# Reciprocals through ScalarE's DMA queue, and the first rows of x loaded as float32 and cast on chip

### Which function is being tuned?

```python
# x: 8 x 2048 x 2048, float32; one batch element per core
qkv = x @ Wqkv.T + b          # 16 query heads of 128, ONE key head, ONE value head
ctx = softmax(causal(q k^T / sqrt(128))) @ v
x   = layernorm(x + ctx @ out_w.T + out_b)
fused = x @ (Wa * col_scale)  # 16 heads of q, k, v; the last 8 columns of q and k
                              # are swapped per head where w_rec > 0.1
ctx = softmax(causal(Q K^T / sqrt(128))) @ V
x   = layernorm(x + ctx @ Wp)
```

### What was edited?

The stores and loads of the reciprocals (`rr`, `rb`) move from SP's queue to ScalarE's, in ScalarE's program order: a tick's `rb` ahead of its other work, its `rr` behind it. A tick's `rb` comes at least 5 us of modelled time after `rr`, where it was 6 (blocks under 56) or 3.5. The first window of x is no longer cast by GpSimd's DMAs: eight float32 loads go out on SP's and ScalarE's queues in turn, and VectorE (even) and ScalarE (odd) cast them. The loads of the second, third and fourth window of x, the order of the filling projections and some other ticks shift.

```diff
     if w == 1:
-        share = [0, 3, 3, 3, 3, 4, 0, 0]
-        out = {0: queries_of(7, 1), 6: [("K", 0, 2), ("V", 0, 2)]}.get(p, [])
-        later = queries_of(0, 2) + queries_of(2, 2) if p == 6 else queries_of(1, 2) + queries_of(3, 2)
+        share = [0, 2, 3, 4, 4, 3, 0, 0]
+        out = {0: queries_of(7, 1), 1: [("K", 0, 2), ("V", 0, 2)]}.get(p, [])
+        later = queries_of(0, 2) + queries_of(1, 2) if p == 6 else queries_of(2, 2)
...
-        first = {0: queries_of(4, 2), 1: queries_of(5, 2), 2: queries_of(6, 2), 3: queries_of(7, 2),
-                 6: [("K", 0, 3), ("V", 0, 3)] + queries_of(0, 3),
-                 7: queries_of(1, 3) + queries_of(2, 3)}.get(p, [])
+        first = {0: queries_of(3, 2) + [("K", 0, 3), ("V", 0, 3)], 1: queries_of(4, 2), 2: queries_of(5, 2),
+                 3: queries_of(6, 2), 4: queries_of(7, 2), 6: queries_of(0, 3) + queries_of(1, 3),
+                 7: queries_of(2, 3)}.get(p, [])
...
-        TICKS[_at + (4 if _u >= 8 else 1)].tags.insert(0, ("spread", _u + 1))
+        TICKS[_at + (1 if _u < 8 else 4 if _u < 16 else 6)].tags.insert(0, ("spread", _u + 1))
...
-    do(max(_i + 1, at_time(start(_i) + (6.0 if _n < 56 else 3.5))), ("rb", _n))
-    NORM_TICK[_n] = at_time(start(_i) + (16.0 if _n < 56 else 11.0))
+    do(max(_i + 1, at_time(start(_i) + 5.0)), ("rb", _n))
+    NORM_TICK[_n] = at_time(start(_i) + (16.0 if _n < 56 else 12.0 if _n < NB1 else 10.0 if _n >= NB - 4 else 14.0))
...
-            do(MID0 + 11, ("weights", _l))
+            do(MID0 + 8, ("weights", _l))
...
-    do(sb_tick(9 + _i, 3), ("x", 2, _i))
-    do(sb_tick(14 + _i, 3), ("x", 3, _i))
+    do(sb_tick([6, 7, 7, 8][_i], [2, 0, 2, 1][_i]), ("x", 2, _i))
+    do(sb_tick(10 + _i, 3), ("x", 3, _i))
...
-        do(GROUP_TICK[("v", H - 1, _e)] + 1, ("wp", _e, _i))
+        do(GROUP_TICK[("v", H - 1, _e)] + 1 + _i, ("wp", _e, _i))
...
-        do(HEAD_TICK[0] - 1, ("blend", 1))
+        do(HEAD_TICK[0] - 4, ("blend", 1))
...
                     if kind in ("K", "V", "Q"):
-                        seen.wait_ge(x_in[group[2]][c // 4], 16)
+                        if group[2] == 0:
+                            seen.wait_ge(x_cast[c // 2 % 2], c // 4 + 1)
+                        else:
+                            seen.wait_ge(x_in[group[2]][c // 4], 16)
...
+                for i in range(1, 8, 2):                      # ScalarE
+                    s.dma_start(xf[i][:, :].rearrange("p (c s) -> p c s", c=2),
+                                xT_d[0, :, 2 * i:2 * i + 2, :]).then_inc(xf_in[i], 16)
+                for i in range(1, 8, 2):
+                    seen.wait_ge(xf_in[i], 16)
+                    s.copy(xw[0][:, i * 1024:(i + 1) * 1024], xf[i][:, :]).then_inc(x_cast[1], 1)
...
                 for tick in TICKS:
                     waiting, older, evicted = older, evicted, []
+                    for what in tick.todo:
+                        if what[0] == "rb":
+                            load_sums(what[1])
...
                         square(gi)
+                    for what in tick.todo:
+                        if what[0] == "rr":
+                            store_sums(what[1])
...
-                load_weights(LOADS[0])
-                for i in range(4):
-                    load_x(0, i)
-                for load in LOADS[1:4]:
+                for load in LOADS[0:4]:
                     load_weights(load)
```

More of the change, by code:

```diff
@@ L546, in build_program @@
     wo = [slot(f"wo{e}", 5 + e) for e in range(4)]
+    xf = [at(f"xf{i}", [128, 1024], F32, A0 + 5 * SLOT + 4096 * i) for i in range(8)]
     WS0 = A0 + 4 * SLOT
@@ L586, in build_program @@
         bo_in = sem("bo_in")
+        xf_in = [sem(f"xf_in{i}") for i in range(8)]
+        x_cast = [sem("x_cast_even"), sem("x_cast_odd")]
         wo_in = [sem(f"wo_in{i}") for i in range(4)]
@@ L858, in square, with store_sums, load_sums @@
                                  accum_out=zsq4[b % 4][:, ew:ew + 1]).then_inc(square_done, 1)
+                def store_sums(n):
+                    seen.wait_ge(misc_out, MISC_NO[("rowsum", n)])
+                    s.dma_start(rr_d[n, :].rearrange("(b j) -> b j", b=16),
+                                recip[n % 2][:, :]).then_inc(rec_out[n % 2], 16)
+                def load_sums(n):
+                    seen.wait_ge(rec_out[n % 2], 16 * (n // 2 + 1))
+                    if n >= N_RB:
+                        seen.wait_ge(norm_done, n - N_RB + 1)
+                    s.dma_start(rb[n % N_RB][:, :],
+                                rr_d[n:n + 1, :].broadcast_to([128, 512])).then_inc(rec_in[n % N_RB], 16)
+                for i in range(1, 8, 2):
[4 more added lines that the diff above has]
+                    s.copy(xw[0][:, i * 1024:(i + 1) * 1024], xf[i][:, :]).then_inc(x_cast[1], 1)
                 seen.wait_ge(const_ok, 3)
@@ L1030, in _ @@
                 v.memset(mhalf[:, :], -0.5).then_inc(const_ok, 1)
+                for i in range(0, 8, 2):
+                    seen.wait_ge(xf_in[i], 16)
+                    v.tensor_copy(xw[0][:, i * 1024:(i + 1) * 1024], xf[i][:, :]).then_inc(x_cast[0], 1)
                 seen.wait_ge(bias_in, 16)
@@ L1136, in load_wo @@
                 def load_wo(e, i):
+                    for k in range(2):
+                        seen.wait_ge(x_cast[k], 4)
                     p.dma_start(wo[e][:, i * 2048:(i + 1) * 2048],
@@ L1186, in _ @@
                 seen = Once(y)
[L1188 to L1198, removed]
                 def turn_values(group):
@@ L1251, in turn @@
                                 transpose=True).then_inc(turned[j % 4], 16)
+                for i in range(0, 8, 2):
+                    y.dma_start(xf[i][:, :].rearrange("p (c s) -> p c s", c=2),
+                                xT_d[0, :, 2 * i:2 * i + 2, :]).then_inc(xf_in[i], 16)
                 y.dma_start(bqk[:, :], bqk_d[:, :]).then_inc(bias_in, 16)
@@ L1257, in _ @@
                     for what in tick.todo:
[L1258 to L1262, removed]
+                        if what[0] == "vturn":
                             turn_values(what[1])
```

### Where does the old version spend its time?

The page is one execution under the profiler, slowest core; times in us unless marked ns, Lnnn a source line. Parts: engine busy times, 40 slices in busy tenths (PEclk is TensorE's granted clock), DMA queues, the critical chain, the costliest instruction groups (busy, mean ns, idle before and its releaser), DMA issues.

```text
span 2030.2 us, 29599 instructions; the slowest of 8 cores (2007.1 to 2030.2 us)
## 1 busy us (share of the span) xinstructions
PE 1908.2 (94%) x9069; PEld 870.6 (43%) x9252; DVE 1037.9 (51%) x1641; ACT 935.2 (46%) x1260; POOL 419.0 (21%) x526
## 2 busy tenths in 40 slices
PE   6997988999999799989999999999999999899996
PEld 2443443444444344434444444444444444344442
DVE  0323773778798787334454444444444445443332
ACT  1333543656677563134445554545455545532221
POOL 1233332222322112011121122111211221210000
PEclk9998998999999999999999999999999999999998
DMA  9798769847853836563223223323222232853342
GB/s 149 128 156 139 158 145 172 142 104 150 155 95 63 107 91 184 107 141 56 56 49 61 53 53 63 57 54 53 51 60 54 52 63 51 168 143 148 146 164 86
DMA packets 126937, 209.33 MB, mean 103 GB/s; under 512 B 80576, under 2 KB 80576, under 8 KB 118464
## 3 DMA queue, kind: packets, MB, share of 16 engines
q0 software_dynamic: 24192, 88.09, 26.9%
q1 hardware_dynamic: 102592, 119.33, 22.8%
HBM read 227.57 MB, written 42.21 MB: 133 GB/s over the span
## 4 chain that ended last, share of the span: by engine, by line
PE 80%; DMA 10%; issue 3%; DVE 3%; POOL 2%; ACT 1%; SPq 1%; another core or an unknown queue 0%; DVEq 0%; ACTq 0%; POOLq 0%
PE pj L699 60%; PE s_ps L712 9%; PE c_ps L725 9%; DMA rr_res<-recip 3%; DMA rb<-rr_res 3%; DMA xw<-xT 2%; DMA xb_res<-z 1%; PE misc L761 1%; DVE acc L944 1%; DMA ws<-wq 1%; PE misc L745 1%; DVE z L1009 0%; POOL ctx L1102 0%; POOL small L1109 0%; DVE acc L923 0%
## 5 line engine op out<-in xcount | busy, mean ns | idle before, releaser
L839 ACT ACTIVATE pt<-s_ps,mbias 128x1024 bf16<-128x1024 f32 (+1 forms) x608 | 621.0, 1026 | 430.3 <-PE s_ps L712 408.5
L699 PE MATMUL pj<-x2T,ws 128*128 128x512 bf16 x3008 | 711.3, 381 | 10.6 <-DVE ws L1028 5.7
L699 PEld LDWEIGHTS pj<-x2T,ws 128*128 128x128 bf16 x3072 | 293.4, 98 | 345.8 <-issue 17.8
L725 PE MATMUL c_ps<-pt,v 128*128 128x512 bf16 (+3 forms) x1171 | 329.2, 360 | 25.9 <-POOL pt L1080 19.1
L699 PE MATMUL pj<-xw,ws 128*128 128x512 bf16 x1126 | 283.3, 392 | 35.7 <-DMA xw<-xT 19.8
L944 DVE TENSOR_TENSOR acc<-acc,pt 128x1024 f32<-128x1024 f32 x216 | 270.9, 1254 | 29.5 <-ACT pt L839 21.1
L699 PE MATMUL pj<-wo,ctx 128*128 128x512 bf16 x1001 | 248.2, 384 | 4.0 <-POOL ctx L1102 1.9
L699 PE MATMUL pj<-wp,ctx 128*128 128x512 bf16 x1003 | 223.8, 382 | 5.6 <-POOL ctx L1102 4.7
L1102 POOL TENSOR_TENSOR ctx<-cf,rb 128x512 bf16<-128x512 f32 x128 | 171.8, 1343 | 156.5 <-DMA rb<-rr_res 155.9
L899 DVE RECIPROCAL recip<-misc 16x32 f32<-16x32 f32 x128 | 44.0, 344 | 306.7 <-PE misc L761 291.7
L699 PEld LDWEIGHTS pj<-xw,ws 128*128 128x128 bf16 x1152 | 111.5, 100 | 168.6 <-issue 53.6
(11 more groups left out here) (68 smaller groups left out, 1033.4 us busy)
## 6 DMA issues: line engine op xcount, KB each, us to landing
rb<-rr_res SPq DMA_DIRECT2D x128, 256.0 KB, 4.1
ws<-wq POOLq DMA_DIRECT2D x56, 512.0 KB, 9.2
z<-x SPq DMA_DIRECT2D x16, 1024.0 KB, 6.6
x_res<-z SPq DMA_DIRECT2D x16, 1024.0 KB, 4.9
ws<-wqk POOLq DMA_DIRECT2D x32, 512.0 KB, 5.7
z<-x_res SPq DMA_DIRECT2D x16, 1024.0 KB, 4.9
out<-z SPq DMA_DIRECT2D x16, 1024.0 KB, 3.9
xw<-xT POOLq DMA_DIRECT2D x16, 512.0 KB, 14.9
```

The lines of the kernel that those rows point to most:

```text
L699: ins = t.matmul(pj[gi % 2][:, :], lhs, rhs, start=(c == 0), stop=(c == NCH - 1))
L725: ins = t.matmul(c_ps[:, q0:q0 + n], vb[:, c * 128:(c + 1) * 128], pt[g % N_PT][:, o:o + n], start=(st.first and m == 0), stop=(st.last an ...
L839: s.activation(pt[g % N_PT][:, 0:o + n], s_ps[g % 2][:, 0:o + n], AF.Exp, bias=mbias[sid % 4][:, :]).then_inc(exp_done, 1)
```

### What were the times without the change?

| | |
|---|---|
| median of 3 runs | 2033.96 us (2023.21 to 2095.26) |
| profiled execution | 2031.69 us, slowest core's span 2030.2 us |
| spans of the 8 cores | 2007.1 to 2030.2 us |
| TensorE busy | 1908.2 us (94%) |
| VectorE, ScalarE, GpSimd busy | 1037.9, 935.2, 419.0 us |
| mean granted TensorE clock, by core | 0.979 to 0.985 |

### What was expected?

TensorE was taken to bound the kernel, with its idle time and lowered clock to be won. Queueing 30, blend 5 and start 4, less 4 for ScalarE, gave 35 us: 1999 us predicted, range 1970 to 2032.

### What happened to the run time?

New time over old: 1.0267, so slower.

The changed kernel is slower: 2085.4 us median of 4 runs (2081.03 to 2173.52), beside 2033.05 us for the kernel before. The ratio is 1.0267, 95% interval 1.021 to 1.0323.

What follows compares the result with a forecast made beforehand.

Steps and rivals of the forecast that it cites:

- The queueing: Reciprocals' DMAs stand in SP's queue behind megabyte loads and transposes; a queue of their own should win 30 us.
- The 53 us that I had seen: TensorE's idle time and lowered clock around the late reciprocals, about 53 us in three stretches, of which 30 was counted.
- the lowered clock: TensorE's granted clock falls to 0.89, 0.93 and 0.90 around the late reciprocals, worth 5.5, 3.5 and 10 us.
- the three stretches: Places around late reciprocals where TensorE idles 10.8, 6.7 and 17.0 us; the middle is DMA-full, the last has VectorE busy.
- ScalarE's cost: 256 DMA issues and waits for reciprocals and `rr` landing hold up exponentials; 46% busy, two steps ahead: 4 us off.
- The way to the other side: ScalarE stalls behind VectorE's late reciprocals, 1 us at half of 128 blocks: near 2065 us; slower by over 2%: 0.09.
- The start: First window of x no longer waits behind GpSimd's issues but shares DMA engines with six weight loads: 4 us gain.
- The blend: TensorE's single 5.7 us wait for blended weights should go with the earlier blend: 5 us gain.

### Why was the prediction wrong?

The prediction was 1999 us, 35 us faster; measured was 2085.4 us, a ratio of 1.0267. The main cause is that ScalarE, which computes the exponentials, now stands in its program order until a stored reciprocal has landed in DRAM, because the load that reads it back is issued from there. ScalarE waits 110.2 us for that (mean of the cores, none before), and TensorE waits 45.7 us for ScalarE (1.5 before). With the load alone put back on SP, TensorE's waits for ScalarE fell to 3.0 us and the kernel took 2045.93 us, ratio 1.0101; with the queue move alone made to the kernel before, TensorE waited 31.5 us for ScalarE and the kernel took 2063.13 us, ratio 1.0189 (1.0119 to 1.0258). The step of the prediction that failed is the 4 us taken off for ScalarE: it measured some 43 us. The gain from the new queue was put at 30 us and measured some 18, and some 20 us lost to a new order of the projections were not in the sum. As an estimate, 43 and 20 less 18 are 45 of the 52 us that the kernel lost.

**The queueing (30 us of gain): the reading held for the longest stores, the size did not.** I took it that the reciprocals were late because they stood in SP's queue behind megabyte loads and transposes, and that a queue of their own would end that. For the longest stores this is shown. With the rest of the change in place, from 47 to 250 us, the longest 2 KB store took 24.2 us to land with both DMAs on SP, behind the 1 MB load of `bo`, and 8.8 us with the stores alone on ScalarE's queue (means over the cores), while the DMA engines were no less full (a share of 0.84 and 0.87). With the loads on ScalarE's queue as well it took 14.2 us. The median hardly moved: 6.5 us on SP, 5.8 us with the stores alone on ScalarE, 6.1 us with both there. From 820 to 1700 us, at a share near 0.3 for most of the time, the longest landing of either DMA was 5.8 us on the slowest core of the changed kernel; so full engines and full queues go together here, and the median is not taken apart further. The Trainium skill, "DMA: Bandwidth & Descriptors", section "Issuing engines are not separate DMA queues", says that DMAs started by ScalarE, SyncE or GpSimd run on the same 16 DMA engines and interleave; the medians agree, with 6.5 and 5.8 us from either queue, and the longest landings, 24.2 and 8.8 us, show beside it that a large DMA ahead on the same queue still counts.

What landing sooner was worth is another matter. TensorE's waits for everything but ScalarE fell from 97.4 to 79.0 us when the move was made with the rest of the change in place, and from 84.9 to 65.7 us when it was made alone (means over the cores): 18 to 19 us, not 30. The 53 us that I had seen were too many, too: I charged the lowered clock to all of the 200 us of the three stretches (19 us), and TensorE was busy in 165.45 of them, which by the same rule gives an estimate of 15.6.

**ScalarE's cost (4 us): the mechanism was named, its size was off by a factor of ten.** TensorE's waits for ScalarE are 45.7 us, and 3.1 us with both DMAs back on SP; made alone in the kernel before, the move raised them from 1.5 to 31.5 us. I reasoned with averages: 46% busy, two steps ahead. Exponentials started 2.5 to 4.5 us apart around the stall at 195 us, and the store takes 6 us and up to 15 to land there, while the load comes 5 us of modelled time after the store. A store slower than that can hold the next exponential, or the key or query that TensorE needs. One store took 15 us, held an exponential for 11.83 us and TensorE for 9.65 us.

**The way to the other side: right engine, wrong releaser.** I saw the stalls coming from VectorE's late reciprocals, to end near 2065 us. ScalarE's waits for VectorE's reciprocal were 15.9 us before and 13.2 us after (mean of the cores); the wait for the landing, 110.2 us, did it. With the stores on ScalarE, their wait for VectorE included, and the loads on SP the kernel took 2045.93 us, beside 2045.7 us with both on SP.

**What the move did give: waits for masks.** GpSimd masks the probabilities in the same order in which it multiplies with the reciprocals. With both DMAs on SP and the rest of the change in place, TensorE waited 26.6 us for late masks in layer 1; with both on ScalarE 7.3 us. So 19 us went from these waits and 43 us (45.7 less 3.1) were paid. Not all of the 19 need be a faster reciprocal: GpSimd stood 172.8 us for the loaded reciprocals with both on SP and 77.7 us with both on ScalarE, but its waits for exponentials ahead of those masks rose from 219.9 to 293.3 us, so part of what it waited for has only changed its name; the runs do not take the two apart. All waits of TensorE together went from 100.5 to 124.7 us, and its mean granted clock from 0.9784 to 0.9756 (0.0028 of 2063 us is about 6 us). These 24 us and the estimate of 6 us make up the difference between the mean spans of the two kernels (2033.3 and 2063.0 us).

**The start (4 us of gain): no difference.** Put alone into the kernel before, the new start brought the first score 3.8 us later and a ratio of 0.9985 (0.9962 to 1.0007). That part of the sum was small and stayed so.

**The blend (5 us of gain): one wait went, another came.** The 5.7 us that TensorE waited for blended weights at the start of layer 2 have no row in the profile after. But the slowest core there waits 4.9 us for a transposed piece of layer 2's input (`x2T`), 30 us after layer 2's first projections, which the kernel before does not. The gain is too small to be told in the total.

**What I left out: the order of the projections.** The change computes the keys and values of the third window five double blocks sooner, and those of the fourth six sooner. The shares of the output tiles O1 shift with them. I read that part as neutral. With the reciprocals' DMAs on SP, the kernel took 2045.7 us with the new order (ratio 1.0088) and 2029.31 us with the old order and the old ticks of x (0.9987): 1.0%, some 20 us. The early loads of x alone, with the old order, gave 1.001, so it is the order, which needs these loads. In the new order late masks cost TensorE 26.6 us in layer 1, in the old one 9.8 us. That more weight loads meet the reciprocals' DMAs fits the traces; which projection does it stays open.

### What carries over to other kernels?

A DMA that reads back what another DMA has just written carries a wait for that landing, and the wait stands in the program order of whichever engine issues it. Leave such loads on an engine whose delay nobody waits for (SP stood 368.1 us for the same landings before, on the slowest core, and ScalarE's 110.2 us cost far more), and price them on a busy engine by the landing time in the busiest stretch, not by the median over the kernel. A small store can be freed from a large DMA ahead of it by another queue, as the 24.2 and 8.8 us show; what that is worth has to be read from who waits for it, and here the load that follows on the old queue (21.4 us at the longest) took the gain away.

### What did the runs show that I had not expected?

- A 2 KB store landed in 1.3 us at best and, at 47 to 250 us, in 6.1 us (median, SP's queue, before) and 6.3 us (ScalarE's, after), the longest in 21.3 and 15.1 us. Even with nothing but stores on ScalarE's queue the median was 6.0 us and the longest 8.8 us (slowest cores). The Trainium skill, "DMA: Bandwidth & Descriptors", section "Queues, rings and completion order", says that each DMA engine takes its queues in turn, a whole packet at a time, and that a completion lands only after the engine's earlier writes of any queue. This fits a small store that takes more than its 1.3 us on a queue of its own; no run here separates the two rules.
- Order within one queue counts for loads, too. The 8 KB load of `csel`, put behind four 512 KB loads on SP's queue, took 31.9 us to land (3.1 us before). ScalarE's first evictions stood for it, and TensorE lost 1.1 us.
- Loading 4 MB of x as float32 from two queues and casting it on VectorE (0.69 us for 1024 columns) and ScalarE (1.04 us) changed nothing in the time, beside loads that cast on the way.
